# Forming G on two 64-row halves of the TensorE array, with 4 column blocks in the block-diagonal operand in place of 8

## The chip, the cores and the metric

The kernel runs on one core of a Trainium2 chip. The metric is the device time of one execution in microseconds (us), and lower is better. TensorE is called PE below, its weight loads PEld, VectorE DVE, ScalarE ACT, GpSimd POOL and SyncE SP.

## What is computed

A batch of 2048 samples passes through a recommendation tower. 39 embedding tables give each sample a 39 x 16 matrix `e` (39 fields, 16 dimensions). Two interaction layers follow, both summed over the 16 dimensions, and then a small MLP:

```python
X0 = Xi = e                                       # [2048, 39, 16]
for W in (W0, W1):                                # [39*39, 128], [39*128, 128]
    z = einsum('bmd,bnd->bdmn', X0, Xi).reshape(B, 16, -1)
    Xi = einsum('bdp,po->bod', z, W)              # [2048, 128, 16]
    res.append(Xi)
z = sum(concatenate(res, axis=1), axis=-1)        # [2048, 256]
h = relu(concatenate([z, dense_ctx], 1) @ W_top1 + b_top1)
h = relu(h @ W_top2 + b_top2)
y = h @ W_top3                                    # [2048, 1]
```

The second layer needs only its sum over the dimensions, so the kernel first forms G[b, m, n] = sum over d of e[b, m, d] * X1[b, n, d] for each sample b, and then multiplies G by W1.

## The kernel before

The batch is cut into 16 tiles of 128 samples. A step of the program handles several tiles at different stages at once; it has 4 quarters `q` (4 dimensions each) of 8 slots `k`. Each engine has its own instruction order, written out by hand in a function `step(j, u)` with tile t = 2j + u; the first four and the last four steps are written out, the others are a loop of two steps. Engines meet only through semaphores.

In step t, PE works on tile t: it forms pair sums in PSUM (`sum_pairs`, L392, one per slot), ACT squares them (`square`, L558), DVE splits the squares into a high and a low part (`high` L744, `low` L755), and PE multiplies both by W0 (`layer1`, L402 to L404, one quarter later), which gives X1. In the same step PE works on the tile before: in quarter 1, slots 1 to 4, it transposes X1 (`turn_x1`, L419) into PSUM banks `gps0` and `gps1`, from where ACT copies the high part (L586) and DVE the low part (L788, semaphore `x1_low`); from slot 5 of quarter 1 to slot 4 of quarter 2 it forms G (`sum_g`, 8 calls of a pair of groups each). After that come `layer2` (L451, G times W1), `top1` (L461 to L463), `top2` (L472) and `top3` (L480).

A group of G is 8 samples x 16 dimensions = 128 rows. Its weights are the 128 rows x 128 channels of X1; what streams is a block-diagonal operand `xdiag` of 128 rows x (8 x 40) columns, whose block b holds e of sample b (39 fields and a column of ones) and zeros for the other samples. `xdiag` exists as a high and a low part, and so does X1, and a group takes three matmuls of 320 columns: L440, L441, L442. Even groups go to `gps0` and are copied to `gt` by ACT (L551, semaphore `g_even`), odd groups to `gps1` and are copied by DVE (L765, `g_odd`). `xdiag` is made by multiplying `xd` (or `xdl`) by a 0/1 column of `mask`, one block per instruction (`spread` on ACT, L544: 8 for the high part in quarter 3 and 4 for the low part in quarter 0; L799 on DVE: 4 for the low part in quarter 0, slots 1, 3, 5, 7).

All these tensors are float32 or its rounded form float32r. The matmuls of `top3` have weights of one column, and the program sets them up on a part of the array of 128 rows by 32 columns; all other matmuls of the loop are set up on the whole array of 128 by 128.

Of the kernel before, what the change touches and what calls it, by code (L numbers as in the profile page):

```python
# [45 lines left out]
P = 128  # L46
# [14 lines left out]
GROUPS = P // GB  # L61
MX = FIELDS + 1
ZBANKS = 4
FILLS = CHUNKS + 1
ACT_LOW = 4
# [16 lines left out]
def dlrm_tower(nc, ids, ids_rows, dense_t, tables, pick_tables, select, select_t, w0_first, w0_second, w1, w_top1, b_top1, w_top2, b_top2, w_top3, y):  # L82
    with ExitStack() as ctx:
# [26 lines left out]
        xdiag = [sb(f"xdiag_{part}", [P, GROUPS, GB, MX], F32R) for part in ("high", "low")]  # L110
        mask = sb("mask", [P, GB])
# [123 lines left out]
        def _(sp):  # L235
# [38 lines left out]
            def step(j, u):  # L274
                t = 2 * j + u
                if live(j, u, 0):
# [5 lines left out]
                    if live(j, u, 1):  # L282
                        sp.wait_ge(diag_high, GB * t)
                        sp.wait_ge(xdl_made, t)
# [17 lines left out]
        def _(pool):  # L302
# [9 lines left out]
            def gather(t, u):  # L312
# [3 lines left out]
                for f in range(GATHERED):  # L316
# [6 lines left out]
            pool.memset(mask[:], 1.0).then_inc(mask_made, 1)  # L323
            pool.wait_ge(mask_made, 2)
            pool.affine_select(out=mask[:], in_=mask[:], compare_op=ALU.is_ge, fill=0.0, base=0,
                               pattern=[[-D, GB]], channel_multiplier=1).then_inc(mask_made, 1)
            pool.wait_ge(mask_made, 3)
            pool.affine_select(out=mask[:], in_=mask[:], compare_op=ALU.is_ge, fill=0.0, base=D - 1,
                               pattern=[[D, GB]], channel_multiplier=-1).then_inc(mask_made, 1)
            gather(1, 1)  # L330
# [15 lines left out]
        def _(pe):  # L346
# [76 lines left out]
            def sum_g(t, pair):  # L423

                for g in (2 * pair, 2 * pair + 1):
                    if g == 0:
                        pe.wait_ge(diag_high, GB * (t + 1))
                        pe.wait_ge(diag_low_act, ACT_LOW * (t + 1))
                        pe.wait_ge(diag_low_dve, (GB - ACT_LOW) * (t + 1))
                    if g % 4 == 0:  # L430
                        pe.wait_ge(x1_low, 4 * t + g // 4 + 1)
# [90 lines left out]
        def _(act):  # L522
# [12 lines left out]
            def spread(t, part, e):  # L535

                if e == 0:
                    wait(act, g_summed, GROUPS * t)
                    act.wait_ge(mask_made, 4)
# [7 lines left out]
            def copy_g(t, g):  # L547
                act.wait_ge(g_summed, GROUPS * t + g + 1)
                if g == 0:
                    wait(act, r1_copied, t)  # L550
                act.copy(gt[:, :, g * GB:(g + 1) * GB],  # L551
                         gps[g % 2][:, 0:GB * MX].rearrange("n (b m) -> n m b", b=GB)).then_inc(g_even, 1)
# [8 lines left out]
            def step(j, u):  # L561
                t = 2 * j + u
                for q in range(QUARTERS):
                    i = QUARTERS * t + q
                    for k in range(SLOTS):
# [12 lines left out]
                        if q == 3 and live(j, u, 0):  # L578
                            spread(t, 0, k)
                        if q == 0 and k % 2 == 0 and live(j, u, 1):  # L580
                            spread(t - 1, 1, k // 2)
                        if q == 1 and 1 <= k <= 4 and live(j, u, 1):
                            act.wait_ge(x1_turned, 4 * (t - 1) + k)
                            if k == 1:
                                wait(act, g_summed, GROUPS * (t - 1))
                            act.copy(x1[:, 0, 4 * k - 4:4 * k, :].rearrange("p g n -> p (g n)"),  # L586
                                     gps[(k - 1) % 2][:]).then_inc(x1_high, 1)
                        if q == 1 and k >= 5 and live(j, u, 1):
                            copy_g(t - 1, 2 * (k - 5))
# [10 lines left out]
                        if q == 2 and k <= 4 and live(j, u, 1):  # L600
                            copy_g(t - 1, 2 * (k + 3))
# [19 lines left out]
        def _(dve):  # L621
# [139 lines left out]
            def copy_g(t, g):  # L761
# [132 lines left out]
```

## Time and profile before

| | |
|---|---|
| median of 3 runs | 965.59 us (965.12 to 968.3) |
| time of the profiled execution | 967.81 us |
| its span, first to last instruction | 966.1 us |
| mean granted TensorE clock | 0.972 |
| PE, DVE, ACT, POOL busy, share of the span | 85%, 76%, 62%, 59% |
| a step in the middle of the kernel (402.1 to 455.6 us) | 53.5 us |

Times in the profile count from the first instruction. PE rows give a start and a modelled duration, and the durations of neighbouring matmuls overlap; the time that a matmul costs is read from the distance between the starts of two that follow each other without a gap. A "[0.35 <-DVE x L788]" at a row's end is the idle time ahead of it and what ended it.

### The profile page before, as it was taken

How to read it: one execution, taken by the hardware profiler on the slowest of the kernel's cores; microseconds unless marked ns; L12 is line 12 of the kernel's file. 1: busy time of each engine (PE TensorE's matmuls, PEld its weight loads, DVE VectorE, ACT ScalarE, POOL GpSimd, SP SyncE). 2: the span in 40 equal slices, each digit the busy share in tenths (PEclk: the TensorE clock that was granted, in tenths of full speed). 3: DMA queues.
4: the chain of work that ended last, by engine and by line, in shares of the span. 5: the costliest groups of instructions: out<-in, count | busy, mean ns of one | idle time of the engine just before them, and what ended most of it. 6: DMA issues, size and time to landing. Idle time of an engine off the chain costs nothing.

```text
span 966.1 us, 16856 instructions
## 1 busy us (share of the span) xinstructions
PE 824.7 (85%) x5182; PEld 686.8 (71%) x5182; DVE 731.0 (76%) x1437; ACT 603.7 (62%) x1073; POOL 567.0 (59%) x554
## 2 busy tenths in 40 slices
PE   1153789999989997999979997998989999999997
PEld 1032567777878786777868776787877778788887
DVE  5174788889787877889767887878768897879741
ACT  0043758686767766685755867576666767677751
POOL 6777777777787877757474776737575571000000
PEclk9996799999999999999989999999989999999999
DMA  8110102011111102001010201101010110000000
GB/s 241 28 43 18 31 6 44 7 25 26 20 30 21 31 8 44 6 18 29 17 31 3 43 6 25 23 16 30 17 31 4 28 19 15 16 14 15 3 1 1
DMA packets 62647, 24.95 MB, mean 26 GB/s; under 512 B 45398, under 2 KB 58860, under 8 KB 62588
## 3 DMA queue, kind: packets, MB, share of 16 engines
q1 hardware_dynamic: 46204, 20.07, 8.1%
q0 software_dynamic: 16384, 4.23, 5.0%
q8 instruction: 21, 0.34, 0.1%
q14 instruction: 38, 0.31, 0.1%
HBM read 19.11 MB, written 5.15 MB: 25 GB/s over the span
## 4 chain that ended last, share of the span: by engine, by line
PE 51%; DVE 19%; issue 13%; ACT 7%; POOL 7%; DVEq 1%; DMA 1%; ACTq 0%; POOLq 0%
PE mps L451 7%; POOL emb L317 7%; PE x1ps L402 6%; PE zps L392 6%; PE x1ps L403 5%; PE x1ps L404 5%; PE gps L440 4%; DVE zl L755 4%; PE gps L441 4%; PE gps L442 4%; DVE x L788 3%; PE mps L472 3%; DVE zh L744 3%; DVE emb L712 3%; PE gps L370 3%
## 5 line engine op out<-in xcount | busy, mean ns | idle before, releaser
L341 POOL DMA_INDIRECT emb<-tbl_dram,ids_tile x448 | 490.0, 1094 | 135.4 <-issue 135.4
L558 ACT ACTIVATE zf<-zps 128x512 f32<-128x512 f32 (+1 forms) x448 | 265.7, 598 | 149.7 <-PE zps L392 141.2
L755 DVE TENSOR_TENSOR zl<-zf,zh 128x512 fp32r<-128x512 f32 x384 | 261.5, 681 | 0.0
L744 DVE CAST zh<-zf 128x512 fp32r<-128x512 f32 x384 | 172.1, 453 | 102.6 <-ACT zf L558 96.2
L402 PE MATMUL x1ps<-zh,w0h 128*128 128x512 f32 x384 | 213.6, 556 | 29.3 <-ACT x1t L571 24.5
L451 PEld LDWEIGHTS mps<-gt,w_sb 128*128 128x128 f32 x1248 | 183.5, 193 | 21.1 <-ACT gt L551 0.9
L451 PE MATMUL mps<-gt,w_sb 128*128 128x128 f32 x1248 | 184.8, 276 | 0.6 <-ACT gt L551 0.6
L392 PE MATMUL zps<-x3t,sel 117*128 117x512 bf16 (+1 forms) x448 | 172.5, 393 | 4.9 <-DVE x3t L733 4.9
L403 PE MATMUL x1ps<-zl,w0h 128*128 128x512 f32 x384 | 154.5, 402 | 0.0
L404 PE MATMUL x1ps<-zh,w0l 128*128 128x512 f32 x384 | 153.5, 400 | 0.0
L402 PEld LDWEIGHTS x1ps<-zh,w0h 128*128 128x128 f32 x384 | 76.2, 198 | 46.3 <-issue 39.6
L544 ACT ACTIVATE xdiag_high<-xd,mask 128x640 fp32r<-128x640 f32 x128 | 105.6, 825 | 0.0
L551 ACT COPY gt<-gps 128x320 f32<-128x320 f32 x128 | 55.9, 436 | 68.9 <-PE gps L442 68.8
L440 PE MATMUL gps<-xdiag_high,x 128*128 128x320 f32 x256 | 85.8, 335 | 6.0 <-DVE x L788 5.5
L404 PEld LDWEIGHTS x1ps<-zh,w0l 128*128 128x128 f32 x384 | 73.8, 192 | 16.6
L403 PEld LDWEIGHTS x1ps<-zl,w0h 128*128 128x128 f32 x384 | 75.1, 196 | 7.0
L441 PE MATMUL gps<-xdiag_low,x 128*128 128x320 f32 x256 | 79.1, 309 | 0.0
L442 PE MATMUL gps<-xdiag_high,x 128*128 128x320 f32 x256 | 78.8, 308 | 0.0
L317 POOL DMA_INDIRECT emb<-tbl_dram,ids_tile x64 | 67.0, 1046 | 19.5 <-issue 18.9
L765 DVE COPY gt<-gps 128x320 f32<-128x320 f32 x128 | 62.3, 487 | 20.7 <-PE gps L442 19.4
L571 ACT COPY x1t<-x1ps 128x512 f32<-128x512 f32 x64 | 67.1, 1049 | 5.7 <-PE x1ps L406 4.1
L586 ACT CAST x<-gps 128x512 fp32r<-128x512 f32 x64 | 37.5, 587 | 52.0 <-PE gps L419 52.0
(97 smaller groups left out, 1133.2 us busy)
## 6 DMA issues: line engine op xcount, KB each, us to landing
emb<-tbl_dram,ids_tile POOLq DMA_INDIRECT x512
xrows<-xr SPq DMA_DIRECT2D x16, 312.0 KB, 2.2
xd<-xrows SPq DMA_DIRECT2D x16, 312.0 KB
id_low<-low_rows SPq DMA_DIRECT2D x16, 224.0 KB, 3.6
wt<-w_top_dram SPq DMA_DIRECT2D x2, 512.0 KB
densef<-dense_t_dram SPq DMA_DIRECT2D x48, 8.0 KB
gt<-pick_tables_dram SPq DMA_DIRECT2D x1, 496.0 KB, 4.3
x1t<-w_first_dram SPq DMA_DIRECT2D x1, 384.0 KB, 5.2
```

The costliest lines, as they stand in the source:

```text
L317: pool.indirect_dma_start(emb[u][:, f, :], None, tables[f], bass.IndirectOffsetOnAxis(ap=ids_tile[u][:, f:f + 1], axis=0)).then_inc(emb_in ...
L341: pool.indirect_dma_start(emb[u][:, f, :], None, tables[f], bass.IndirectOffsetOnAxis(ap=ids_tile[u][:, f:f + 1], axis=0)).then_inc(emb_in ...
L392: pe.matmul(zps[ZBANK[c]][0:rows, :], sel[:, c * P:c * P + rows], x3t[q % 2][:], start=True, stop=True).then_inc(s_summed, 1)
L402: pe.matmul(x1ps[:], w0h[:, c, :], zh[:, k, :], start=(c == 0), stop=False)
L403: pe.matmul(x1ps[:], w0h[:, c, :], zl[:, k, :], start=False, stop=False)
L404: pe.matmul(x1ps[:], w0l[:, c, :], zh[:, k, :], start=False, stop=False).then_inc(x1_summed, 1)
L440: pe.matmul(out, x1[:, 0, g, :], high, start=True, stop=False)
L441: pe.matmul(out, x1[:, 0, g, :], low, start=False, stop=False)
L451: last = pe.matmul(mps[:, 0:P], w1_sb[:, m, :], gt[:, m, :], start=(m == 0), stop=(m == FIELDS - 1))
L558: act.activation(zf[(FILLS * q + c) % ZRING][0:rows, :], zps[ZBANK[c]][0:rows, :], ACT.Square).then_inc(squared, 1)
L744: dve.tensor_copy(zh[:, (CHUNKS * q + c) % SRING, :], src[:]).then_inc(high_made, 1)
L755: dve.tensor_tensor(zl[:, k, :], src[:], zh[:, k, :], ALU.subtract).then_inc(low_made, 1)
```

## The change

G's 128 rows are used as two halves of 64 rows. Each half holds 4 samples, is multiplied by a block-diagonal operand of 4 column blocks (4 x 40 = 160 columns), and has its own PSUM bank; block e of the operand serves sample e of the first half and sample 4 + e of the second, so `mask` gets 4 columns, each the sum of two old ones. A group takes 6 matmuls of 160 columns in place of 3 of 320, alternating between the halves. A bank holds the same half of both groups of a pair. ACT copies `gps0` and DVE `gps1`, each once per pair as before, and a pair waits until both copies of the pair before are done.

```diff
-ACT_LOW = 4
+HALVES = 2
+HB = GB // HALVES
+ACT_LOW = 2
...
-        xdiag = [sb(f"xdiag_{part}", [P, GROUPS, GB, MX], F32R) for part in ("high", "low")]
-        mask = sb("mask", [P, GB])
+        xdiag = [sb(f"xdiag_{part}", [P, GROUPS, HB, MX], F32R) for part in ("high", "low")]
+        mask = sb("mask", [P, HB])
+        mask_rows = sb("mask_rows", [P, GB])
...
+            pool.tensor_tensor(mask[:], mask_rows[:, 0:HB], mask_rows[:, HB:GB], ALU.add).then_inc(mask_made, 1)
...
             def sum_g(t, pair):
 
+                if pair == 0:
+                    pe.wait_ge(diag_high, HB * (t + 1))
+                    pe.wait_ge(diag_low_act, ACT_LOW * (t + 1))
+                    pe.wait_ge(diag_low_dve, (HB - ACT_LOW) * (t + 1))
+                    pe.wait_ge(x1_low, 4 * t + 4)
+                else:
+                    pe.wait_ge(g_even, 8 * t + pair)
+                    pe.wait_ge(g_odd, 8 * t + pair)
                 for g in (2 * pair, 2 * pair + 1):
...
-                    if g < 2:
-                        pe.wait_ge(x1_low, 4 * t + 3 + g)
-                    elif g % 2 == 0:
-                        pe.wait_ge(g_even, 8 * t + g // 2)
-                    else:
-                        pe.wait_ge(g_odd, 8 * t + g // 2)
-                    high, low = [x[:, g, :, :].rearrange("p b m -> p (b m)") for x in xdiag]
-                    out = gps[g % 2][:, 0:GB * MX]
-                    pe.matmul(out, x1[:, 0, g, :], high, start=True, stop=False)
-                    pe.matmul(out, x1[:, 0, g, :], low, start=False, stop=False)
-                    pe.matmul(out, x1[:, 1, g, :], high, start=False, stop=True).then_inc(g_summed, 1)
+                    for x1_part, x_part in ((0, 0), (0, 1), (1, 0)):
+                        for half in range(HALVES):
+                            rows = slice(half * P // HALVES, (half + 1) * P // HALVES)
+                            last = pe.matmul(gps[half][:, (g % 2) * HB * MX:(g % 2 + 1) * HB * MX], x1[rows, x1_part, g, :],
+                                             xdiag[x_part][rows, g, :, :].rearrange("p b m -> p (b m)"),
+                                             start=(x1_part + x_part == 0), stop=(x1_part == 1))
+                last.then_inc(g_summed, 1)
...
                         if k < FILLS and live(j, u, 0):
                             square(i, q, k)
-                        if q == 3 and live(j, u, 0):
-                            spread(t, 0, k)
-                        if q == 0 and k % 2 == 0 and live(j, u, 1):
-                            spread(t - 1, 1, k // 2)
+                        if q == 3 and k % 2 == 1 and live(j, u, 0):
+                            spread(t, 0, k // 2)
+                        if q == 0 and k in (0, 4) and live(j, u, 1):
+                            spread(t - 1, 1, k // 4)
...
-                        if q == 0 and k % 2 == 1 and live(j, u, 1):
-                            e = ACT_LOW + k // 2
+                        if q == 0 and k in (1, 5) and live(j, u, 1):
+                            e = ACT_LOW + k // 4
```

On PE, this is the piece of the program before around the second and third pair of a tile, from slot 6 of quarter 1. Between the pairs stands one matmul of `layer1`, L406.

```order
L440 MATMUL gps<-xdiag_high,x 128x320
L441 MATMUL gps<-xdiag_low,x 128x320
L442 MATMUL gps<-xdiag_high,x 128x320
L440 MATMUL gps<-xdiag_high,x 128x320
L441 MATMUL gps<-xdiag_low,x 128x320
L442 MATMUL gps<-xdiag_high,x 128x320
L406 MATMUL x1ps<-zrest,w0restr 128x512
L435 REGISTER_ALU
L440 MATMUL gps<-xdiag_high,x 128x320
L441 MATMUL gps<-xdiag_low,x 128x320
```

The same piece of the changed program, whose `sum_g` is at L443 and whose `layer1` tail is at L412:

```order
L443 MATMUL gps<-xdiag_high,x 128x160 x2
L443 MATMUL gps<-xdiag_low,x 128x160 x2
L443 MATMUL gps<-xdiag_high,x 128x160 x4
L443 MATMUL gps<-xdiag_low,x 128x160 x2
L443 MATMUL gps<-xdiag_high,x 128x160 x2
L412 MATMUL x1ps<-zrest,w0restr 128x512
L437 REGISTER_ALU
L443 MATMUL gps<-xdiag_high,x 128x160 x2
```

A pair has 12 matmuls in place of 6, each with weights of its own, and its place among the others is the same.

On DVE, this is the piece before from slot 6 of quarter 0 to slot 1 of quarter 1; L712 adds up a looked-up embedding, L799 is the `spread` of slot 7, and L788 is the first low part of X1 for G.

```order
L701 TENSOR_TENSOR xdh<-gps,block_mask 128x480
L758 TENSOR_TENSOR zrest<-zf,zrest 32x512
L712 TENSOR_REDUCE emb<-xdh 128x48
L799 TENSOR_SCALAR xdiag_low<-xdl,mask 128x16x40
L744 CAST zh<-zf 128x512 x2
L755 TENSOR_TENSOR zl<-zf,zh 128x512
L788 TENSOR_TENSOR x<-gps,x 128x512
```

And the same piece of the changed program (its lines are 4 higher):

```order
L705 TENSOR_TENSOR xdh<-gps,block_mask 128x480
L762 TENSOR_TENSOR zrest<-zf,zrest 32x512
L716 TENSOR_REDUCE emb<-xdh 128x48
L748 CAST zh<-zf 128x512 x2
L759 TENSOR_TENSOR zl<-zf,zh 128x512
L792 TENSOR_TENSOR x<-gps,x 128x512
```

The `spread` of slot 7 is gone, and so is that of slot 3; those of slots 1 and 5 stay.

## Rows read from the trace of the kernel before

**Rows 1.** The page: the span and the engines' busy time.
```profile
span 966.1 us, 16856 instructions
...
PE 824.7 (85%) x5182; PEld 686.8 (71%) x5182; DVE 731.0 (76%) x1437; ACT 603.7 (62%) x1073; POOL 567.0 (59%) x554
```

**Rows 2.** Busy time by stretch of one tile; PEclk is the granted clock.
```profile
core 0: us, PE busy (x) PEld busy (x) DVE busy (x) ACT busy (x) POOL busy (x), PEclk, DMA share, GB/s
402.10:408.70 6.60, 6.59 (x43) 5.93 (x43) 4.49 (x9) 4.21 (x11) 4.93 (x6) 1.00 0.07 6
408.70:417.70 9.00, 9.00 (x54) 7.37 (x53) 6.47 (x14) 5.33 (x13) 0.74 (x1) 1.00 0.02 2
...
421.60:433.40 11.80, 10.23 (x65) 8.78 (x65) 11.57 (x25) 11.05 (x18) 9.36 (x9) 1.00 0.07 7
433.40:441.60 8.20, 8.20 (x64) 7.23 (x65) 5.58 (x12) 4.83 (x8) 6.37 (x7) 1.00 0.46 76
...
446.20:455.60 9.40, 8.68 (x59) 7.29 (x59) 9.37 (x18) 4.96 (x9) 7.41 (x7) 1.00 0.06 5
```

**Rows 3.** PE's timeline over a slot of quarter 2: start, duration, line, operation.
```profile
408.71 0.39 PE L392 MATMUL zps<-x3t,sel 117*128 117x512 bf16 x1
...
409.41 0.40 PE L404 MATMUL x1ps<-zh,w0l 128*128 128x512 f32 x1
409.64 0.31 PE L440 MATMUL gps<-xdiag_high,x 128*128 128x320 f32 x1
409.79 0.31 PE L441 MATMUL gps<-xdiag_low,x 128*128 128x320 f32 x1
...
410.52 0.39 PE L392 MATMUL zps<-x3t,sel 117*128 117x512 bf16 x1
```

**Rows 4.** PE's timeline around `layer2` matmuls with 128 columns and float32 weights.
```profile
437.09 0.61 PE L451 MATMUL mps<-gt,w_sb 128*128 128x128 f32 x4
437.53 0.38 PE L392 MATMUL zps<-x3t,sel 117*128 117x512 bf16 x1
```

**Rows 5.** PE's timeline around the four matmuls of `top3`.
```profile
412.17 0.31 PE L442 MATMUL gps<-xdiag_high,x 128*128 128x320 f32 x1
412.41 0.60 PE L480 MATMUL mps<-h,wt 128*1 128x128 f32 x4
412.94 0.39 PE L392 MATMUL zps<-x3t,sel 117*128 117x512 bf16 x1
```

**Rows 6.** PE's timeline at the second group of a tile, after a wait.
```profile
402.11 0.41 PE L440 MATMUL gps<-xdiag_high,x 128*128 128x320 f32 x1 [0.35 <-DVE x L788]
402.36 0.31 PE L441 MATMUL gps<-xdiag_low,x 128*128 128x320 f32 x1
...
402.65 0.38 PE L392 MATMUL zps<-x3t,sel 117*96 117x512 bf16 x1
```

**Rows 7.** PE's timeline from the second to the third pair.
```profile
404.44 0.40 PE L406 MATMUL x1ps<-zrest,w0restr 96*128 96x512 f32 x1
404.68 0.41 PE L440 MATMUL gps<-xdiag_high,x 128*128 128x320 f32 x1
...
405.22 0.38 PE L440 MATMUL gps<-xdiag_high,x 128*128 128x320 f32 x1
```

**Rows 8.** Timeline of PE, then of DVE: a last matmul and its copy.
```profile
408.56 0.31 PE L442 MATMUL gps<-xdiag_high,x 128*128 128x320 f32 x1
...
408.90 0.49 DVE L765 COPY gt<-gps 128x320 f32<-128x320 f32 x1 [0.47 <-PE gps L442]
```

**Rows 9.** DVE's timeline at the `spread` of slot 7.
```profile
447.83 0.53 DVE L799 TENSOR_SCALAR xdiag_low<-xdl,mask 128x640 fp32r<-128x640 f32 x1
448.29 0.74 DVE L744 CAST zh<-zf 128x512 fp32r<-128x512 f32 x2
```

**Rows 10.** PE's timeline in the last tile: the first matmul of two following pairs.
```profile
941.91 0.38 PE L440 MATMUL gps<-xdiag_high,x 128*128 128x320 f32 x1 [0.17 <-ACT gt L551]
...
943.11 0.41 PE L440 MATMUL gps<-xdiag_high,x 128*128 128x320 f32 x1
```

More of the change, by code:

```diff
@@ L61 @@
 GROUPS = P // GB
+PAIRS_G = GROUPS // 2
 MX = FIELDS + 1
@@ L282, in step @@
                     if live(j, u, 1):
-                        sp.wait_ge(diag_high, GB * t)
+                        sp.wait_ge(diag_high, HB * t)
                         sp.wait_ge(xdl_made, t)
@@ L537, in spread @@
                 if e == 0:
-                    wait(act, g_summed, GROUPS * t)
-                    act.wait_ge(mask_made, 4)
+                    wait(act, g_summed, PAIRS_G * t)
+                    act.wait_ge(mask_made, 5)
                     if part == 0:
@@ L545, in spread, with copy_g @@
                                ).then_inc((diag_high, diag_low_act)[part], 1)
-            def copy_g(t, g):
-                act.wait_ge(g_summed, GROUPS * t + g + 1)
-                if g == 0:
+            def copy_g(t, pair):
+                act.wait_ge(g_summed, PAIRS_G * t + pair + 1)
+                if pair == 0:
                     wait(act, r1_copied, t)
-                act.copy(gt[:, :, g * GB:(g + 1) * GB],
-                         gps[g % 2][:, 0:GB * MX].rearrange("n (b m) -> n m b", b=GB)).then_inc(g_even, 1)
+                act.copy(gt[:, :, pair * 2 * GB:(pair + 1) * 2 * GB].rearrange("n m (g b) -> n m g b", g=2)[:, :, :, 0:HB],
+                         gps[0][:, 0:2 * HB * MX].rearrange("n (g b m) -> n m g b", g=2, b=HB)).then_inc(g_even, 1)
             def square(i, q, c):
@@ L584, in step @@
                             if k == 1:
-                                wait(act, g_summed, GROUPS * (t - 1))
+                                wait(act, g_summed, PAIRS_G * (t - 1))
                             act.copy(x1[:, 0, 4 * k - 4:4 * k, :].rearrange("p g n -> p (g n)"),
@@ L588, in step @@
                         if q == 1 and k >= 5 and live(j, u, 1):
-                            copy_g(t - 1, 2 * (k - 5))
+                            copy_g(t - 1, k - 5)
                         if q == 1 and k == 6 and live(j, u, 2):
@@ L759, in low, with copy_g @@
                                       ).then_inc(low_made, 1)
-            def copy_g(t, g):
-                dve.wait_ge(g_summed, GROUPS * t + g + 1)
-                if g == 1:
+            def copy_g(t, pair):
+                dve.wait_ge(g_summed, PAIRS_G * t + pair + 1)
+                if pair == 0:
                     wait(dve, r1_copied, t)
-                dve.tensor_copy(gt[:, :, g * GB:(g + 1) * GB],
-                                gps[g % 2][:, 0:GB * MX].rearrange("n (b m) -> n m b", b=GB)).then_inc(g_odd, 1)
+                dve.tensor_copy(gt[:, :, pair * 2 * GB:(pair + 1) * 2 * GB].rearrange("n m (g b) -> n m g b", g=2)[:, :, :, HB:GB],
+                                gps[1][:, 0:2 * HB * MX].rearrange("n (g b m) -> n m g b", g=2, b=HB)).then_inc(g_odd, 1)
             def step(j, u):
@@ L812, in step @@
                             wait(dve, diag_low_act, ACT_LOW * t)
-                            wait(dve, diag_low_dve, (GB - ACT_LOW) * t)
+                            wait(dve, diag_low_dve, (HB - ACT_LOW) * t)
                             dve.wait_ge(picked, 2 * (min(t + 2, TILES) if isinstance(t, int) else t + 2))
```

23 lines of the change are left out of this document (9 added, 14 removed).

## The prediction

> **What bounds the kernel now.** I read the page first. PE is busy for 85% of the span and DVE for 76% [rows 1], and a share like that says only that PE leads on average. So I cut one tile in the middle of the kernel, 402.1 to 455.6 us, into stretches that each have one limit [rows 2]. The reader is to see in each which engine has next to no idle time.
>
> - 402.1 to 417.7 us holds seven and a half of G's eight pairs. PE is busy for 6.59 of 6.60 and 9.00 of 9.00 us, DVE for 6.47 and ACT for 5.33 of the latter 9.00. PE is the bound.
> - 421.6 to 433.4 us: DVE is busy 11.57 of 11.80 us, PE 10.23. The `spread` on ACT lies here and in the next stretch.
> - 433.4 to 441.6 us: PE is full again (8.20 of 8.20), ACT has 4.83.
> - 446.2 to 455.6 us: DVE is full (9.37 of 9.40), PE has 8.68. This stretch ends with the low part of X1 that G waits for.
>
> The granted clock is 1.00 in all of them, the 2.4 GHz level. So what PE does in G counts in full, what DVE does in its stretches counts in full, and what ACT sheds is off the path.
>
> **What PE pays for G today.** In a slot of quarter 2 the six matmuls of a pair run from 409.64 to 410.52 us, 0.88 us or 0.147 each [rows 3]. 512 columns cost 0.23 (409.41 to 409.64) and 320 cost 0.147, so a column costs 0.00043 us and 160 columns would cost about 0.08, if nothing else bound them. Something else does: each matmul has its own weights. In `layer2` four instructions with 128 float32 weight columns take 0.44 us, 0.11 each [rows 4]. Where PE restarts after a wait, the first matmul of 320 columns takes 0.25 us to the next (402.11 to 402.36) and not 0.147 [rows 6], so a load that nothing hides costs 0.10. A load of 128 float32 columns takes 0.10 to 0.11 us: less than the 0.147 that it hides behind today, more than the 0.08 that it would hide behind after the change.
>
> **The change, part by part.**
>
> *The matmuls of a pair.* 12 matmuls of 160 columns, alternating between halves. If the two halves run side by side, their loads too, a pair is six steps, each as long as a load, 0.11. If the loads of the halves go one after another, it is 12 x 0.11 = 1.32 us. No row shows two halves at work, so these are the two ends. What the rows show one after another are loads that share all their rows; the halves share no row, neither in the array nor in the memory that feeds it, so I take the first: five steps of 0.11 and a last stream of 0.08 behind an opening load of 0.10.
>
> The Trainium skill, TensorEngine Tiling (Array Packing), section Tiling Modes, says that different tiles can execute weight loads and matmuls in parallel; by it a pair is the 0.73 us of six side-by-side steps, by the row on loads alone it would be 1.4. The trace before has no two tiles at work and can't decide between them.
>
> *The switch of the array.* Each pair now stands between matmuls that use the whole array. The one switch that the trace has is that of `top3`, which uses 128 rows by 32 columns [rows 5]. From L442 to the first L480 it is 0.24 us, where a 320-column matmul takes 0.147: 0.09 for going in. From 412.41 four of them and the way out take 0.53 us until L392; at 0.11 each they would take 0.44, so coming out costs 0.09 to 0.10. I take the same for the halves: 0.09 in, 0.10 out. After going in, the first load can't have been fetched under the stream before, so its 0.10 counts too. The bounds are nothing for a switch, if one by rows is free, and these values.
>
> A pair thus costs 0.09 + 0.10 + 5 x 0.11 + 0.08 + 0.10 = 0.92 us in place of 0.88: +0.04, and for the seven pairs 1 to 7 +0.28 us a tile. That is the heart of the forecast: the halves save 0.88 - 0.66 = 0.22 and the two switches with the uncovered load take it back.
>
> *Pair 0* now waits as a whole for the last low part of X1, where before only its second group did. After that wait came 0.54 us (402.11 to 402.65 [rows 6]); now it is 0.10 + 5 x 0.11 + 0.08 + 0.10 = 0.83. +0.29.
>
> *The way out of pair 2* leads to `top2`, whose float32 weights can't be loaded under the stream: +0.10.
>
> *Both banks per pair.* A pair waits for both copies of the pair before. A copy starts 0.34 us after the start of the last matmul and takes 0.49 on DVE [rows 8]; with 160 columns less to stream the 0.34 becomes 0.27. Copies are thus done 0.76 us after the last matmul starts, and PE sees it by 0.81. In quarter 2 the work between two pairs is 0.93 us (408.71 to 409.64 [rows 3]), which covers it. Between pairs 1 and 2 stands only L406, 0.24 us [rows 7]: 0.08 + 0.10 + 0.24 + 0.10 for its own uncovered load is 0.52, so PE stands for 0.29. The 0.09 for going in falls into that, which leaves 0.20; today the same place already costs 0.10 (404.68 to 405.22 is 0.54 where 0.44 is due [rows 7]). +0.10. What queues behind PE there is `top2`, which has slack only in so far as PE itself has: none.
>
> *DVE* loses two of its four `spread`s. That of slot 3 lies in the stretch in which DVE is busy for 5.58 of 8.20 us [rows 2], so it is worth nothing. That of slot 7 lies in DVE's full stretch: 447.83 to 448.29 is 0.46 us [rows 9], and what follows it up to the last low part of X1 moves up. PE has 9.40 - 8.68 = 0.72 idle there [rows 2] and can follow. -0.46.
>
> *ACT* loses 4 + 2 `spread`s of some 0.8 us a tile. They lie in stretches that DVE or PE bounds; cover gone would only matter if ACT became late, and it gets less work. 0. *POOL* adds one instruction on 4 columns at the start, under the first gather. 0. The copies move the same 320 elements each. 0.
>
> Sum a tile: 0.28 + 0.29 + 0.10 + 0.10 - 0.46 = +0.31 us. For 15 tiles +4.7. In the last tile nothing else runs between the pairs. There a pair takes 1.20 us today (941.91 to 943.11 [rows 10]); after, 0.10 + 0.55 + 0.27 + 0.49 + 0.05 = 1.46, some six times +0.26, so +1.5. Together +6 us. The profiled execution took 967.8 us with a span of 966.1, 2 us above the median of 965.6; I add to the median: **972 us**.
>
> **The rivals.**
>
> 1. *The loads of the halves go one after another.* For it: every pair of loads that the trace shows. Against: they share rows. Each pair then has 6 more steps of 0.11, 0.66 us; 8 x 16 pairs give +84 on top of 972: **1056 us**. It shows itself at once, in a pair of over 1.4 us.
> 2. *A half can't load under its own stream* (no spare set of weights in this form). Then a step is 0.11 + 0.07, five more times 0.07 per pair, 0.35 x 128 = +45: **1017 us**. Against: today loads hide under streams everywhere [rows 3].
> 3. *The other side: switching to halves costs nothing and the opening load is hidden.* For it: `top3` cuts the array by columns, this change by rows, and what is shown for the one needn't hold for the other. A pair is then 0.66 us: seven times -0.22; pair 0 is 0.73 for 0.54, +0.19; between pairs 1 and 2 PE stands 0.81 - 0.08 - 0.24 = 0.49, less the 0.10 of today, +0.39; DVE -0.46. Sum -1.42 a tile, 15 tiles: -21, **944 us**. It decides from a switch below about 0.12 us for both ways with the load: there my sum of +0.31 a tile turns negative when pairs 1 to 7 each lose 0.04.
>
> The Trainium skill, TensorE: Matmul & The Clock Gate, section LDWEIGHTS, has a load's time go by its columns and not by its rows, 128 / 1.2 GHz = 107 ns; the 0.11 us of the trace agrees, and by it a load of 64 rows is no shorter than one of 128.
>
> **How the numbers follow.** Forecast as summed (960 to 985): 0.45. Rival 1: 0.28. Rival 2: 0.10. Rival 3: 0.17. The range of all cases would be 944 to 1056; leaving out the far end of rival 3 gives **950 to 1060**. A difference under 0.3% (3 us) is about what a measurement of this kernel can't tell from none. Rivals 1 and 2 are slower (0.38), rival 3 is faster (0.17). The forecast's +6 has terms of 0.05 us a pair, or 6 us in all, that could be off: of its 0.45 I give 0.32 to slower, 0.10 to same, 0.03 to faster. Faster 0.20, same 0.10, slower 0.70.
>
> **What would show it.** Right: within a pair, starts of the same half 0.11 us apart, and both halves' starts close together; L443's first load 0.2 us or more after the stream before; L398 about 0.2 after the last matmul of a pair; PE idle for 0.3 us ahead of pair 2, ended by a copy; DVE's first L792 of a tile 0.46 us nearer to L716. PE busy about the same in 408.7 to 417.7's counterpart. Wrong: a pair of 0.66 us wall time (rival 3), or of 1.4 (rival 1). It would also be wrong if dispatch of 24 instructions (12 loads, 12 matmuls) in 0.65 us were too fast for PE's queue, or if the clock fell in a stretch of G that now has more idle time.

## The result, and the profile after

The changed kernel takes 988.8 us (median of 4 runs, 988.42 to 989.83), the kernel before 966.5 on the same chip (4 runs, 965.12 to 968.3). The ratio is 1.0231, with a 95% interval of 1.021 to 1.0252: 22 us slower where 6 were forecast. The profiled execution took 988.42 us with a span of 986.7, 20.6 longer than the span of before [rows 1].

The page of the changed kernel, its head (busy time and its share of the span, then the granted clock in 40 slices, in tenths of full speed):

```profile
span 986.7 us, 18312 instructions
...
PE 835.1 (85%) x5950; PEld 675.3 (68%) x5950; DVE 715.8 (73%) x1405; ACT 533.9 (54%) x977; POOL 564.2 (57%) x555
...
PEclk9577879999999998999989999999989999999988
```

And that of the kernel before, of which only the clock is new:

```profile
PEclk9996799999999999999989999999989999999999
```

Against [rows 1] PE is busy for 10.4 us more, DVE for 15.2 and ACT for 69.8 us less. The clock rows differ in the slice of 123 to 148 us (7 for 9) and in the last two (8 for 9), where G has little or no other work between its pairs. (They differ in slices 2 to 5 too, ahead of any G; those vary from kernel to kernel with the same code there, 999 in e4 and 957 in e6, and both start G at 131.4 us.)

**Inside a pair.** PE's timeline of the changed kernel at pair 0, then between pairs 1 and 2, and below that in a slot of quarter 2 (start, duration, operation; xN counts both halves):

```profile
409.52 0.34 PE L443 MATMUL gps<-xdiag_high,x 64*128 64x160 f32 x2 [0.73 <-DVE x L792]
...
410.35 0.42 PE L398 MATMUL zps<-x3t,sel 117*96 117x512 bf16 x1
...
412.02 0.27 PE L443 MATMUL gps<-xdiag_high,x 64*128 64x160 f32 x2
412.22 0.50 PE L412 MATMUL x1ps<-zrest,w0restr 96*128 96x512 f32 x1
413.00 0.34 PE L443 MATMUL gps<-xdiag_high,x 64*128 64x160 f32 x2 [0.28 <-DVE gt L769]
...
416.89 0.39 PE L398 MATMUL zps<-x3t,sel 117*128 117x512 bf16 x1
...
417.58 0.40 PE L410 MATMUL x1ps<-zh,w0l 128*128 128x512 f32 x1
417.90 0.35 PE L443 MATMUL gps<-xdiag_high,x 64*128 64x160 f32 x2
418.08 0.27 PE L443 MATMUL gps<-xdiag_low,x 64*128 64x160 f32 x2
418.19 0.39 PE L443 MATMUL gps<-xdiag_high,x 64*128 64x160 f32 x4
418.42 0.28 PE L443 MATMUL gps<-xdiag_low,x 64*128 64x160 f32 x2
418.53 0.27 PE L443 MATMUL gps<-xdiag_high,x 64*128 64x160 f32 x2
418.74 0.39 PE L398 MATMUL zps<-x3t,sel 117*128 117x512 bf16 x1
```

A step here is a load of weights and the stream that uses them, read from one start to the next. In the slot the pair's six steps start at 417.90, 418.08, 418.19, 418.30 (the second of two in the row of four), 418.42 and 418.53, each 0.11 after the one before; only the first is longer (0.18). Twelve matmuls in six steps: the halves run side by side, loads too. From L410 to the first of them it is 0.32 where a stream of 512 columns takes 0.23, so 0.09 goes in; the way out takes 0.21 from the last step (418.53 to 418.74). The pair takes 417.90 to 418.74 and the 0.09 ahead of it, 0.93 us, against 0.88 in [rows 3].

**The wait for both copies.** The rows from 412.02 to 413.00 are the place between pairs 1 and 2. The last step of pair 1 starts at 412.02. DVE's timeline of the changed kernel has the copy of its bank:

```profile
412.38 0.48 DVE L769 COPY gt<-gps 128x320 f32<-128x320 f32 x1
```

It starts 0.36 us after the last step and is done at 412.86; PE goes on at 413.00, 0.98 after that last step.

**Both ends.** Stretches of the changed kernel: the first tile's G (132.2 to 150.3), then the last tile's (948.0 to 965.1) and what follows it.

```profile
core 0: us, PE busy (x) PEld busy (x) DVE busy (x) ACT busy (x) POOL busy (x), PEclk, DMA share, GB/s
132.20:138.10 5.90, 5.09 (x54) 3.87 (x54) 4.40 (x9) 3.33 (x6) 4.62 (x5) 1.00 0.05 6
138.10:148.30 10.20, 10.20 (x55) 7.14 (x52) 4.86 (x10) 3.07 (x6) 8.14 (x10) 0.50 0.06 6
...
948.00:950.30 2.30, 1.62 (x24) 1.49 (x24) 0.49 (x1) 0.43 (x1) 0.00 (x0) 1.00 0.00 0
950.30:957.10 6.80, 6.12 (x40) 5.64 (x36) 0.98 (x2) 1.90 (x6) 0.00 (x0) 0.51 0.01 2
957.10:960.90 3.80, 2.44 (x33) 2.06 (x32) 1.00 (x3) 1.40 (x5) 0.00 (x0) 0.95 0.00 0
960.90:971.30 10.40, 9.09 (x53) 8.16 (x52) 1.86 (x5) 1.70 (x5) 0.00 (x0) 0.52 0.01 2
971.30:986.70 15.40, 11.17 (x95) 10.33 (x93) 0.00 (x0) 2.29 (x8) 0.00 (x0) 1.00 0.00 0
```

The same places of the kernel before: the first tile's G, the last tile's, and what follows.

```profile
131.00:145.20 14.20, 12.82 (x72) 10.65 (x73) 11.71 (x25) 7.46 (x15) 11.22 (x13) 1.00 0.06 5
935.30:946.60 11.30, 10.97 (x68) 8.72 (x67) 3.87 (x8) 4.59 (x14) 0.00 (x0) 1.00 0.01 1
946.60:966.00 19.40, 14.62 (x122) 13.55 (x121) 0.90 (x3) 3.01 (x10) 0.00 (x0) 1.00 0.00 1
```

Before, the clock is 1.00 in all three. After, it stands at half, the 1.2 GHz level, for 10.2 us of the first tile's G, and for most of two stretches of 6.8 and 10.4 us (means 0.51 and 0.52) from the last tile's G on, some 17 us. What PE did ahead of each fall: 5.09 us busy of 5.90, and 1.62 of 2.30, in bursts with a wait between. The last tile on PE's timeline:

```profile
947.98 0.34 PE L443 MATMUL gps<-xdiag_high,x 64*128 64x160 f32 x2 [0.43 <-DVE x L792]
...
949.55 0.34 PE L443 MATMUL gps<-xdiag_high,x 64*128 64x160 f32 x2 [0.68 <-DVE gt L769]
...
951.12 0.50 PE L443 MATMUL gps<-xdiag_high,x 64*128 64x160 f32 x2 [0.68 <-DVE gt L769]
951.39 0.45 PE L443 MATMUL gps<-xdiag_low,x 64*128 64x160 f32 x2
...
952.62 3.78 PE L476 MATMUL mps<-h,wt 128*128 128x128 f32 x16
956.33 0.50 PE L443 MATMUL gps<-xdiag_high,x 64*128 64x160 f32 x2
```

A pair takes 1.57 us (947.98 to 949.55, and again to 951.12) where it took 1.20 [rows 10]; 0.68 of it is PE waiting for a copy. In the third pair, at half clock, a step takes twice as long, and the 16 matmuls of `top2` behind it take 3.7 us.

**Where the 20.6 us are.** From the starts of G's first and last matmul in each tile, before and after:

| | before | after | difference |
|---|---|---|---|
| G of the first tile starts | 131.0 | 132.2 | +1.2 |
| it lasts | 14.39 | 18.08 | +3.7 |
| G of the second tile starts | 183.2 | 188.7 | +5.5 |
| G of the 15th tile starts | 893.2 | 904.8 | +11.6 |
| one tile between these (13) | 54.62 | 55.08 | +0.46 |
| G of the last tile starts | 935.3 | 948.0 | +12.7 |
| it lasts | 11.62 | 17.14 | +5.5 |
| from its last matmul to the span's end | 19.2 | 21.6 | +2.4 |

The steady tiles bring +6 (13 x 0.46), near the forecast's +4.0 for 13 of them. The ends bring most of the rest: +3.7 in the first tile's G, +5.5 + 2.4 in the last and behind it, where the forecast had +1.5 in all. (The 11.25 and 19.5 us that some expectations below give for the kernel before count to the first matmul of G's last group, 946.53, and not to its last one, 946.90.)

### The profile page after: what moved, and what is told of

Read it like the earlier page. It is cut to its first block, busy times and chain, and to the rows that moved or that the text cites. A ratio compares the mean times of both kernels' runs of the same rounds, so it can differ in the third digit from the quotient of the medians.

```text
span 986.7 us, 18312 instructions
## 1 busy us (share of the span) xinstructions
PE 835.1 (85%) x5950; PEld 675.3 (68%) x5950; DVE 715.8 (73%) x1405; ACT 533.9 (54%) x977; POOL 564.2 (57%) x555
## 4 chain that ended last, share of the span: by engine, by line
PE 50%; DVE 20%; issue 14%; ACT 8%; POOL 7%; DVEq 1%; DMA 1%; ACTq 0%; POOLq 0%
PE gps L443 10%; PE mps L455 8%; POOL emb L321 7%; PE zps L398 6%; PE x1ps L408 6%; PE x1ps L410 5%; PE x1ps L409 5%; DVE zl L759 4%; DVE x L792 4%; PE mps L476 3%; ACT zf L562 3%; DVE emb L716 3%; PE gps L376 2%; DVE zh L748 2%; ACT xr L534 2%
## 5 line engine op out<-in xcount | busy, mean ns | idle before, releaser
L748 DVE CAST zh<-zf 128x512 fp32r<-128x512 f32 x384 | 170.1, 448 | 115.5 <-ACT zf L562 99.6
L455 PEld LDWEIGHTS mps<-gt,w_sb 128*128 128x128 f32 x1248 | 186.6, 196 | 21.0 <-ACT gt L555 0.8
L455 PE MATMUL mps<-gt,w_sb 128*128 128x128 f32 x1248 | 187.9, 280 | 0.6 <-ACT gt L555 0.6
L398 PE MATMUL zps<-x3t,sel 117*128 117x512 bf16 (+1 forms) x448 | 174.0, 396 | 8.2 <-DVE x3t L737 4.7
L410 PE MATMUL x1ps<-zh,w0l 128*128 128x512 f32 x384 | 155.1, 404 | 0.0
L409 PE MATMUL x1ps<-zl,w0h 128*128 128x512 f32 x384 | 154.3, 402 | 0.0
L443 PE MATMUL gps<-xdiag_high,x 64*128 64x160 f32 x1024 | 119.3, 295 | 21.9 <-DVE x L792 12.4
L443 PEld LDWEIGHTS gps<-xdiag_high,x 64*128 64x128 f32 x1024 | 93.3, 193 | 60.3 <-issue 39.3
L410 PEld LDWEIGHTS x1ps<-zh,w0l 128*128 128x128 f32 x384 | 74.2, 193 | 17.5
L409 PEld LDWEIGHTS x1ps<-zl,w0h 128*128 128x128 f32 x384 | 75.5, 197 | 7.4
L321 POOL DMA_INDIRECT emb<-tbl_dram,ids_tile x64 | 67.5, 1055 | 19.5 <-issue 18.9
L443 PE MATMUL gps<-xdiag_low,x 64*128 64x160 f32 x512 | 74.3, 279 | 0.0
L398 PEld LDWEIGHTS zps<-x3t,sel 117*128 117x128 bf16 (+1 forms) x448 | 45.8, 103 | 28.1 <-issue 12.3
L376 PE MATMUL gps<-picks_high,xrem 128*128 128x128 bf16 (+1 forms) x112 | 26.8, 259 | 44.2 <-DVE xrem L695 44.2
```

The costliest lines, as they stand in the source:

```text
L321: pool.indirect_dma_start(emb[u][:, f, :], None, tables[f], bass.IndirectOffsetOnAxis(ap=ids_tile[u][:, f:f + 1], axis=0)).then_inc(emb_in ...
L398: pe.matmul(zps[ZBANK[c]][0:rows, :], sel[:, c * P:c * P + rows], x3t[q % 2][:], start=True, stop=True).then_inc(s_summed, 1)
L409: pe.matmul(x1ps[:], w0h[:, c, :], zl[:, k, :], start=False, stop=False)
L410: pe.matmul(x1ps[:], w0l[:, c, :], zh[:, k, :], start=False, stop=False).then_inc(x1_summed, 1)
L443: last = pe.matmul(gps[half][:, (g % 2) * HB * MX:(g % 2 + 1) * HB * MX], x1[rows, x1_part, g, :], xdiag[x_part][rows, g, :, :].rearrange( ...
L455: last = pe.matmul(mps[:, 0:P], w1_sb[:, m, :], gt[:, m, :], start=(m == 0), stop=(m == FIELDS - 1))
```

## The experiments

What had to be told apart: whether the time is lost in the array (switches, short streams), in the waits for both copies, or in the clock at the ends. "Filled" below means matmuls whose result nothing reads. The letters in the expectations are names of theories for the run at hand; their numbers say what each wants. The kernel before ran beside each: 967.04 us (8 runs) for e1, e2, e3 and e5, 966.27 (11 runs) for e4, e6, e7 and e8, 966.48 (17 runs) for e9 and e10.

### e1_whole_array: the change without the halves

```
-                        for half in range(HALVES):
-                            rows = slice(half * P // HALVES, (half + 1) * P // HALVES)
-                            last = pe.matmul(gps[half][:, ...], x1[rows, x1_part, g, :],
-                                             xdiag[x_part][rows, g, :, :]...,
+                        last = pe.matmul(gps[0][:, ...], x1[:, x1_part, g, :],
+                                         xdiag[x_part][:, g, :, :]...,
```

> The changed kernel, but G's matmuls use the whole array again: per group three matmuls of 128 rows and 160 columns into the first bank, in place of six of 64 rows. It leaves out the second half of G (its copies read old data), and keeps the number of steps in time, the copies, the waits and the order. Theory A (a switch costs 0.09 us in and 0.10 out and leaves 0.10 of the first load uncovered): a pair falls from 0.92 to 0.66 us, and a tile by 7 x 0.26 = 1.8 us or a little more, so 14 tiles give about -26 us on 989, and the first and last tile some more: 955 to 963. Rival B (the switches are nearly free and the loss lies in the waits for both copies alone): under 5 us faster, 984 to 989.

Measured: 963.88 us (5 runs, 962.22 to 965.55), ratio 0.9967 (0.9952 to 0.9982), 25 us below the changed kernel and 0.9 above theory A's range. A tile takes 53.86 us, 1.22 less than after. In the profiled executions (963.8 and 986.7 us) the 13 steady tiles bring 15.9 of the 22.9 us between them; 5.6 of the other 7.0 are at the two ends, where this kernel is at half clock for less time (3.4 us for 10.2 in the first tile). PE's timeline of this kernel:

```profile
404.18 0.31 PE L441 MATMUL gps<-xdiag_high,x 128*128 128x160 f32 x1 [0.73 <-DVE gt L767]
...
407.56 0.39 PE L398 MATMUL zps<-x3t,sel 117*128 117x512 bf16 x1
...
408.25 0.40 PE L410 MATMUL x1ps<-zh,w0l 128*128 128x512 f32 x1
408.48 0.24 PE L441 MATMUL gps<-xdiag_high,x 128*128 128x160 f32 x1
408.55 0.28 PE L441 MATMUL gps<-xdiag_low,x 128*128 128x160 f32 x1
408.67 0.39 PE L441 MATMUL gps<-xdiag_high,x 128*128 128x160 f32 x2
...
409.00 0.27 PE L441 MATMUL gps<-xdiag_high,x 128*128 128x160 f32 x1
409.12 0.39 PE L398 MATMUL zps<-x3t,sel 117*128 117x512 bf16 x1
```

The steps are 0.11 here too, with one matmul each: with 160 columns a step is as long as a load [rows 4], on the halves and on the whole array. Without the switches a slot takes 1.56 us (407.56 to 409.12) in place of 1.85 (416.89 to 418.74 after), 0.29 less, as the terms of the switches and the uncovered load (0.09 + 0.10 + 0.10) say. It comes apart as they do: from L410 to the first step 0.23 (0.32 after), the first step 0.07 (0.18), from the last step to L398 0.12 (0.21). Eight slots would give 2.3 us a tile, but only 1.22 arrive: PE gets ahead and then waits 0.73 us for the copy. So the switches and the uncovered load cost what was forecast, and the copies stand close behind them.

### e3_waits_alone: the waits of the change on the matmuls of before

```
+                if pair == 0:
+                    pe.wait_ge(x1_low, 4 * t + 4)
...
+                else:
+                    pe.wait_ge(g_even, 8 * t + pair)
+                    pe.wait_ge(g_odd, 8 * t + pair)
                 for g in (2 * pair, 2 * pair + 1):
...
+                last.then_inc(g_summed, 1)
```

> The kernel before with its own matmuls (whole array, 320 columns, 8 blocks), but with the waits of the changed kernel: a pair starts when both copies of the pair before are done, pair 0 waits for the whole of X1, and a copy waits for its whole pair. Theory A: pair 0 costs +0.44 us a tile, pair 2 stands about 0.5 us where it stood 0.1 (+0.4), and nothing is saved on DVE: +0.8 us a tile, +12 in all; in the last tile pairs wait for copies: +3, and +5 more if the clock falls there: 978 to 986. Rival E (the waits are the whole loss of the change and the array costs nothing): 985 to 995.

Measured: 988.63 us (4 runs, 985.55 to 988.91), ratio 1.0225 (1.0208 to 1.0242). That is in the upper of the two ranges: the waits alone, with no half, no switch and no saving on DVE, cost as much as the whole change by the median. It is the same total by another road: in the profiled execution (985.55 us, the fastest of the four; the others took 988.4 to 988.9) the 13 steady tiles bring +12.5 of the 17.7 us above before, the 15th +1.2 and the last tile's G +2.6, where the changed kernel has +6, +1.1 and +5.5. Two rows of PE's timeline and three stretches (first tile's G, last tile's, what follows):

```profile
407.51 0.42 PE L436 MATMUL gps<-xdiag_high,x 128*128 128x320 f32 x1 [0.84 <-DVE x L785]
...
411.25 0.38 PE L436 MATMUL gps<-xdiag_high,x 128*128 128x320 f32 x1 [0.57 <-DVE gt L762]
```

```profile
131.70:145.30 13.60, 12.56 (x71) 10.28 (x72) 9.46 (x20) 6.91 (x14) 10.53 (x13) 1.00 0.07 6
950.40:964.40 14.00, 10.46 (x66) 8.77 (x67) 3.44 (x7) 4.69 (x14) 0.00 (x0) 1.00 0.00 0
964.40:984.00 19.60, 14.57 (x122) 13.49 (x120) 0.90 (x3) 3.01 (x10) 0.00 (x0) 1.00 0.00 1
```

Pair 2 waits 0.57 us for the copy, pair 0 for the whole of X1, and a tile takes 55.58 us, +0.96. The last tile's G takes 14.23 us, +2.6: 3.5 us of idle PE in 14, and yet the clock stays at 1.00 in this execution. So waiting alone need not bring the clock down. Whether it held in the three longer ones isn't recorded. In the changed kernel it fell where such waits stand between steps of 160 columns.

### e5_less_on_dve: the kernel before, with the low `spread`s of slots 3 and 7 on ACT

```
-ACT_LOW = 4
+ACT_LOW = 6
...
-                        if q == 0 and k % 2 == 1 and live(j, u, 1):
-                            e = ACT_LOW + k // 2
+                        if q == 0 and k in (1, 5) and live(j, u, 1):
+                            e = ACT_LOW + k // 4
```

> The kernel before, with the low-part spreads of slots 3 and 7 of quarter 0 moved from DVE to ACT (ACT then makes 6 of 8 blocks, in slots 0, 1, 2, 3, 4 and 6). It measures the part of the change that unloads DVE by itself. Theory A: the spread of slot 7 lies in DVE's full stretch and gives back 0.46 to 0.58 us a tile, so -6.5 to -8 us: 957 to 960. Rival F (PE or ACT bounds there as well, and DVE's gain in the changed kernel comes from something else): within 2 us of before, 964 to 967.

Measured: 958.22 us (4 runs, 956.45 to 959.67), ratio 0.9915 (0.9898 to 0.9931). A tile takes 54.05 us, 0.57 less. The forecast's -0.46 for DVE is real, a little larger, and to be had without the change.

With e3 the steady tile comes apart, if the parts add up, which these two runs assume. By the averages of 13 tiles the waits are +0.96 and less work on DVE -0.57, together +0.39; the changed kernel has +0.46. But in every kernel the clock falls in four of the 13 tiles, for some 24 us in all before and after and for 17 in e3, and that is in the averages. The four tiles between these (from the 6th, 8th, 10th and 12th G to the next), with a clock of 1.00, take 53.50 us before, 53.94 after, 54.71 in e3 and 52.93 in e5: the waits +1.21, DVE -0.57, together +0.64, where the changed kernel has +0.44. By these the halves give back some 0.2 us a tile on top of such waits; 0.16 of it is pair 0, which takes 0.99 us behind its wait in e3 (407.51 to 408.50) and 0.83 after. So what the halves do in the array is small either way, and its sign depends on the tiles that are taken.

### e2_filled_ends, e6_filled_start, e9_filled_end: work for PE in the gaps of the ends

In e2 three matmuls of 512 columns stand ahead of pairs 2 and 3 of the first tile and ahead of pairs 1, 2 and 4 to 7 of the last; e6 has those of the first tile alone, e9 those of the last.

```
+                if isinstance(t, int) and (t == TILES - 1 and pair not in (0, 3) or t == 0 and pair in (2, 3)):
+                    spare = mps if t == 0 else zps[1]
+                    for _ in range(3):
+                        pe.matmul(spare[:], identb[:], picks[0][:, 0:512], start=True, stop=True)
```

> The changed kernel with three bfloat16 matmuls of 512 columns, whose result nobody reads, in each of eight gaps in which PE waits for copies: ahead of pairs 2 and 3 of the first tile and of pairs 1, 2 and 4 to 7 of the last tile. Theory C (the stretches at half clock in G of the first and last tile come from PE standing still between the pairs, and cost more than the standing itself): the granted clock stays at 1.00 there, G of the first tile falls from 18.1 to about 14.5 us and of the last from 17.1 to about 13 in spite of the added work, and what follows is shorter too: 976 to 981. Rival D (the waits themselves are the loss, and the clock is a side effect): the added matmuls bring nothing or cost up to 3 us: 988 to 992.

> The changed kernel with the three unread bfloat16 matmuls ahead of pairs 2 and 3 of the first tile alone, none in the last. It separates the two ends. Theory C: the first tile's G falls from 18.1 to about 14.5 us and no later stretch changes: 984 to 986. Rival D (the first tile's loss is its waits): 988 to 990, since the added matmuls fill time that is lost anyway. If the two ends of the run before with both fillers were independent, this gives a third of its gain.

> The changed kernel with the unread bfloat16 matmuls in the last tile alone, ahead of pairs 1, 2 and 4 to 7. PE stays busy there and still waits for every copy. Theory C: the clock holds, the last tile's G falls from 17.1 to 13.5 us, which is what the waits by themselves cost (before: 11.25), and the tail from 21.6 to 19.1: -6 us, 982 to 984. With the second banks, which take the waits away as well, it was 978.8. Rival: the filling costs what the clock gives, 987 to 990.

Measured: e2 979.88 us (4 runs, 974.43 to 987.75), ratio 1.0161 (1.0104 to 1.0218); e6 983.82 (5 runs, 982.55 to 985.47), ratio 1.018 (1.0158 to 1.0201); e9 982.18 (6 runs, 977.75 to 984.75), ratio 1.0151 (1.0124 to 1.0178). Stretches of e2, the execution of 974.43 us: first tile's G, last tile's, what follows.

```profile
131.80:145.90 14.10, 14.03 (x128) 9.83 (x130) 10.08 (x21) 7.05 (x14) 11.12 (x13) 1.00 0.09 8
940.00:953.60 13.60, 13.18 (x131) 9.28 (x134) 3.44 (x7) 4.69 (x14) 0.00 (x0) 1.00 0.01 1
953.60:972.70 19.10, 14.25 (x124) 13.28 (x120) 0.90 (x3) 3.01 (x10) 0.00 (x0) 1.00 0.00 1
```

And of e9, the first tile's G (unfilled) and the last tile's (filled):

```profile
133.70:152.60 18.90, 18.77 (x122) 13.80 (x122) 10.30 (x21) 7.41 (x14) 14.67 (x17) 0.64 0.09 7
950.30:963.90 13.60, 13.56 (x134) 9.30 (x134) 3.44 (x7) 4.69 (x14) 0.00 (x0) 1.00 0.01 1
```

More work for PE makes the kernel shorter. e2 and e9 lie in theory C's ranges, e6 0.2 us below it. Where it is filled the clock is 1.00 in the profiled executions, and the first tile's G takes 13.9 us (18.08 after), the last one's 13.5 (17.14) with 19.1 behind it (21.6); where it isn't, the clock falls (in e9 for 13.7 us in the first tile, G 18.78; in e6 the last G takes 17.22). The fillers change nothing of the matmuls, the waits or the copies of G, so what they give back is the clock's: 5.0 us for the first tile, 6.6 for the last, by the medians. That e2's single runs lie 13 us apart stays open: the longer ones have a lower mean clock over the span (0.979 and 0.977 for 974.43 and 975.99; 0.965 and 0.962 for 983.78 and 987.75), but where the clock fell in those isn't recorded. The mean alone can mislead: the four runs of the changed kernel lie within 1.4 us with means of 0.941 to 0.960, and the profiled one, with 0.941, is at half clock from 22.1 to 59.6 us, ahead of any G.

### e4_second_banks: no wait for copies in the last tile

Every other pair of the last tile goes to `zps[2]` and `zps[3]`, which are free by then.

```
+        def banks(t, pair):
+            return zps[2:4] if isinstance(t, int) and t == TILES - 1 and pair % 2 else gps
...
+                elif isinstance(t, int) and t == TILES - 1:
+                    if pair == 1:
+                        pe.wait_ge(squared, FILLS * QUARTERS * TILES)
+                    else:
+                        pe.wait_ge(g_even, 8 * t + pair - 1)
+                        pe.wait_ge(g_odd, 8 * t + pair - 1)
```

> The changed kernel, but in the last tile, where the pair sums need no banks any more, every other pair of G goes to two of their banks, so that no pair waits for the copies of the one just before. Theory C (waits at the end cost their own length and, through the clock, as much again): G of the last tile falls from 17.1 to 9.5 to 10 us, the granted clock stays at 1.00 to the end, and the 21.6 us behind it become 19.5: 977 to 980. Rival G (the last tile's G is slow since half-array matmuls or the code of the written-out steps are slow there): G keeps 13 us or more, 983 or above.

Measured: 978.82 us (5 runs, 976.92 to 979.07), ratio 1.0127 (1.0107 to 1.0147), 10 us below the changed kernel. Its last tile's G and what follows:

```profile
946.70:956.20 9.50, 8.83 (x116) 7.87 (x116) 3.44 (x7) 4.45 (x14) 0.00 (x0) 1.00 0.01 2
956.20:975.20 19.00, 14.10 (x120) 13.21 (x118) 0.90 (x3) 3.04 (x11) 0.00 (x0) 1.00 0.00 1
```

The last G takes 9.35 us in place of 17.14, at 1.00, and its first tile's is as after (18.08). The matmuls still have 160 columns on halves: without the waits these alone didn't bring the clock down either. It fell where waits and short steps came together. Part of the 10 us isn't the clock's: this G is also 2.3 us shorter than before (11.62), since the waits that the kernel before has there are gone too.

### e7_best_before and e8_one_on_dve: the kernel before, with what was learnt

e7 is e5 with four banks in turn in the last tile (first cut); e8 moves one low `spread` more on top of it (second cut), so that DVE keeps only that of slot 1.

```
+        def bank_of(t, g):
+            return (gps + zps[2:4])[g % 4] if isinstance(t, int) and t == TILES - 1 else gps[g % 2]
...
-ACT_LOW = 6
+ACT_LOW = 7
```

> The kernel before with two edits: the low-part spreads of slots 3 and 7 on ACT, as measured alone at 958.2 us, and in the last tile four banks in turn for the groups of G in place of two. The groups of the last tile then needn't wait for a copy: G there took 11.25 us and should take 8 x 0.88 + 2 x 1 = 9.2 to 9.7. Theory: 956 to 957. Rival: PE's other waits in the last tile take its place and nothing is gained, 958 to 959.

> As the run before, with the spread of slot 5 on ACT too (7 of 8 blocks on ACT, in slots 0 to 6; DVE keeps that of slot 1). Theory A: slot 5 also lies in DVE's full stretch, 441.6 to 455.6 us, so another 0.46 us a tile: -6.5, about 950. Rival H (ACT has a square of 0.5 and a spread of 0.8 us in every slot of 1.36 us and becomes late, or DVE's chain now waits for ACT and PE): 956 or above.

Measured: e7 957.8 us (6 runs, 955.47 to 958.42), ratio 0.9909 (0.989 to 0.9927); its last tile's G takes 10.06 us in place of 11.62. The median is some 1 us above what was expected and can't be told from e5. e8 949.55 us (5 runs, 948.55 to 950.79), ratio 0.9824 (0.9804 to 0.9844): the best of all. From its page (span 949.1 us):

```profile
PE 819.7 (86%) x5182; PEld 684.8 (72%) x5182; DVE 709.0 (75%) x1389; ACT 637.4 (67%) x1121; POOL 561.6 (59%) x554
```

DVE has 22.0 us less work than in [rows 1], ACT 33.7 more, and a tile takes 53.60 us, 1.02 less than before. ACT takes it in without becoming the bound.

### e10_mended_change: the change with all of it

The change with second banks in the last tile (e4), fillers in the first (e6), and a third low `spread` on ACT.

```
-ACT_LOW = 2
+ACT_LOW = 3
...
-                        if q == 0 and k in (1, 5) and live(j, u, 1):
+                        if q == 0 and k == 1 and live(j, u, 1):
```

> The changed kernel with all that the runs so far found: second banks for every other pair of the last tile (-10), the unread matmuls ahead of pairs 2 and 3 of the first tile (-5), and the low-part spread of slot 5 moved from DVE to ACT (DVE keeps that of slot 1, ACT makes 3 of 4). The last gave 8 us to the kernel with the whole array. Theory: the losses at the ends are gone, what stays is the +0.8 us a tile of PE in G, which DVE's two freed spreads pay for: 965 to 968. Rival: with PE the bound of G in every slot, DVE's third gain is not followed by PE: 972 to 975.

Measured: 971.66 us (12 runs, 964.85 to 977.67), ratio 1.005 (1.0021 to 1.0079). The profiled execution, 965.3 us, has 13.91 us for the first G, 9.34 for the last, 19.1 behind it and 54.54 a tile, as the theory of this run wants. The median lies between the two expectations: runs with a mean clock of 0.972 to 0.973 took 965 to 968 us, those with 0.942 to 0.965 took 970 to 978. Which stretch the others lose is open, as in e2. Neither the fillers in the first tile nor the second banks scatter by themselves: e6's five runs lie within 2.9 us, e4's five within 2.2. Even at its best the mended change only comes level with the kernel before, and e8 is 22 us below its median.

## Why the prediction was off

The direction and the terms in the array were right; the size was not, +22.3 us for +6. The step that failed is "In the last tile nothing else runs between the pairs. ... so +1.5", together with what it left out, a term for the first tile. In its place the runs showed +7.9 us in the last tile's G and behind it and +3.7 in the first tile's, most of it PE at half clock; 5.0 and 6.6 us of it come back when the clock is kept up (e6, e9).

1. **Halves side by side: right.** Six steps of 0.11 a pair, and 0.93 us with both switches for the forecast 0.92. Rivals 1 and 2 fell with it. The Trainium skill, TensorEngine Tiling (Array Packing), section Tiling Modes, has different tiles do their loads and matmuls in parallel; the trace agrees, with twelve matmuls in six steps of 0.11 us.
2. **Cutting by rows has a switch of its own: right,** 0.09 in and 0.09 to 0.10 out, as at `top3` [rows 5]. e1 without it has a slot shorter by 0.29. Rival 3 fell. Its bound was wrong, though: my sum of +0.31 a tile turns negative once each of seven pairs loses more than 0.044, that is with the switches and the load below some 0.25 us, not 0.12. The Trainium skill, TensorEngine Tiling (Array Packing), section Tiling Modes, says that changing the mode drains TensorE; the 0.09 in and 0.09 out that e1 doesn't have agree in kind.
3. **Pair 0: right.** 0.83 us (the first two rows of PE's timeline above, 409.52 to 410.35), as summed.
4. **The wait for both copies: right in kind, too small.** From a pair's last step to PE's going on I counted 0.27 + 0.49 + 0.05 = 0.81; it is 0.98 (412.02 to 413.00). The copy starts after 0.36, not 0.27, though half as many columns stream, and PE starts 0.14 after its end. From L412 to `top2`'s first matmul (L476) it is now 1.64 us (412.22 to 413.86, whose row is not shown), where from L406 it was 1.29: +0.35 for the wait, pair 2 and its way out, of which 0.24 were forecast (0.10 + 0.04 + 0.10).
5. **DVE: right.** From L695 to the last low part of X1 it is 21.41 us for 21.99, -0.58 where -0.46 was forecast, and -0.57 in e5. With the measured sizes (a slot with a pair takes 1.85 us for 1.81, so 0.04 a pair) the sum of a tile is 6 x 0.04 + 0.29 + 0.35 - 0.58 = +0.30, next to the forecast's +0.31; the tiles follow each other 0.46 later each, 0.44 in the four with a full clock. The 0.14 to 0.16 between them, 2 us in 13 tiles, lies in no single wait that I could name.
6. **The last tile: the waits themselves were too small by a little.** A pair is 1.57 us for the forecast 1.46: the 0.17 of point 4 again, less 0.06, as the first to the last step is 0.59 us (947.98 to 948.57) and not 0.65. Six times +0.37 is 2.2, not 1.5; e3 has +2.6 for the waits without the halves.
7. **The clock: missed.** The prediction named it in half a sentence at its end as something that would make it wrong, and gave it neither a price nor a chance. After, it is at the 1.2 GHz level for 10.2 us at the start and some 17 at the end. e6 and e9 give back 5.0 and 6.6 us by keeping it up, e4 gives back 10.0 by taking the waits away. The row to look at was there: a pair of the last tile took 1.20 us already where 0.88 was due ([rows 3], [rows 10]), and longer gaps between shorter streams were my own forecast. With 5.0 and 6.6 us off, if they add up, the changed kernel would stand at 977.2, 10.7 above before, where the forecast had 6. The rest is made of smaller misses: some 2 us in the steady tiles, some 1 in the last tile's waits, and the two parts below.

Two small parts aren't settled. The 15th tile takes 1.1 us more (43.2 us from its G to the last one's, 42.1 before); e3 has it too (43.3), e1 hasn't (41.9). The +1.2 ahead of the first G need not be the change's: over the profiled executions of all these kernels that start lies between 127.4 us (e5) and 133.7 (e9).

## What to carry to other kernels

Price a change not only in the steady tile: look at the first and the last one, where no other stage fills the gaps, and ask what the clock does there once waits get longer and streams shorter. Cutting the array in two saved streaming columns here only down to the length of a load: 160 columns (0.08, an estimate from [rows 3]) ran in steps of 0.11, and two switches a pair took what was left. A wait for two banks in place of one, put on the matmuls of before, cost as much in all as the whole change, and the part of the edit that helped, fewer `spread`s on DVE, needed none of the rest: taken one step further, and with four banks in the last tile, it gives 17 us on the kernel before.

## What the runs showed of the hardware that was not expected

- The granted clock can fall in a stretch in which PE is never idle for long: in the changed kernel's profiled execution it did with waits of 0.68 us between bursts of six steps in the last tile, and of 0.44 and 0.35 in the first. PE's timeline of the changed kernel at pairs 2 and 3 of the first tile:

```profile
135.86 0.34 PE L443 MATMUL gps<-xdiag_high,x 64*128 64x160 f32 x2 [0.44 <-DVE gt L769]
...
137.43 0.34 PE L443 MATMUL gps<-xdiag_high,x 64*128 64x160 f32 x2 [0.35 <-DVE gt L769]
```

- In one profiled execution each, it did not fall in the last tile with the same waits and 320 columns a step (e3, 10.46 of 14.00 us busy), nor with 160 columns and no waits for the pair just before (e4). With whole-array steps of 160 columns and the waits (e1) it fell for long in the last tile, and was 0.88 over the first tile's G. Two stretches of e1's last tile:

```profile
926.90:930.30 3.40, 2.05 (x15) 1.80 (x16) 0.98 (x2) 1.42 (x5) 0.00 (x0) 1.00 0.00 0
930.30:933.80 3.50, 3.50 (x19) 3.50 (x19) 0.49 (x1) 0.91 (x3) 0.00 (x0) 0.51 0.00 0
```

- Matmuls whose result nobody reads paid for themselves: 18 of them in the last tile took 6.6 us off, 6 in the first 5.0, by the medians.
- At half clock a step of a load and a stream of 160 columns takes 0.21 to 0.22 us instead of 0.11 (951.39 to 951.61), and one of 512 columns 0.43 instead of 0.23 (L409 at 139.16, L410 at 139.59): steps as long as a load slowed down as fully as long streams did.
